# A chunked recurrence and its routing tail put in another order, with the scaling of the normalised tile on VectorE

## The diff under test

Of the seven tiles `rp` and the six tiles `rd` each set becomes one tile with the level as a dimension, and `put_apart` copies several levels in one operation, in two parts that stand in other places of ScalarE's program: the first after `keys`, the second at the head of the next step. `normed` moves to VectorE, as one multiplication and one addition with broadcast factors, at the head of the step; `tokens` moves there too. `hidden` makes the logits first. Half of the clearing at the start goes to GpSimd. In the tail the running totals of experts are replaced by one sum for each batch, with more matmuls in `ranks`; `choose_experts` is split; the row marks of the first batch are made by ScalarE, in two operations for each mark; and the table is made in two halves, one for each choice.

```diff
@@ -1013,12 +1013,12 @@
     rate = t["rate"]
-    rd = [sb(f"rd{l}", [P, COLS // 2]) if l else None for l in range(LEVELS)]
+    rd = sb("rd", [P, LEVELS - 1, COLS // 2])
     kq = [two(f"kq{l}", [P, COLS]) if l else None for l in range(LEVELS)]
...
     A = two("A", [P, HEADS, CH])
-    rp = [two(f"rp{l}", [P, Q, 2, HALF]) for l in range(LEVELS)]
+    rp = two("rp", [P, LEVELS, Q, 2, HALF])
     left, right = (sb(s, [P, Q, CH * 4]) for s in ("left", "right"))
@@ -1158,7 +1162,9 @@
                 pe.wait_ge(kq_ready, j + 1)
-                pe.wait_ge(spread_ready, j + 1)
+                pe.wait_ge(spread_ready, 2 * j + 1)
+            if b == 0 and u == 2:
+                pe.wait_ge(spread_ready, 2 * j + 2)
             if u == 0 and n:
@@ -1198,9 +1204,10 @@
             for kk in range(KC):
-                nc.tensor.matmul(ph, xT[:, kk, :], wmx[:, KC + kk, 0:D], start=(kk == 0), stop=(kk == KC - 1))
+                last = nc.tensor.matmul(plog, xT[:, kk, :], wmx[:, KC + kk, D:XD], start=(kk == 0), stop=(kk == KC - 1))
+            last.then_inc(logit_done, 1)
             for kk in range(KC):
-                last = nc.tensor.matmul(plog, xT[:, kk, :], wmx[:, KC + kk, D:XD], start=(kk == 0), stop=(kk == KC - 1))
+                last = nc.tensor.matmul(ph, xT[:, kk, :], wmx[:, KC + kk, 0:D], start=(kk == 0), stop=(kk == KC - 1))
             last.then_inc(h_done, 1)
@@ -1237,20 +1244,31 @@
             pe.wait_ge(both_ready, i + 1)
-            cols = slice(lo * E2, hi * E2)
-            nc.tensor.matmul(rank_p[i][:, cols], t["before"][:], both[:, lo:hi].rearrange("p n e -> p (n e)"), start=True,
-                             stop=False)
-            last = nc.tensor.matmul(rank_p[i][:, cols], t["ones"][:], cum[:, lo:hi].rearrange("p n e -> p (n e)"), start=False,
-                                    stop=True)
+            wide = lambda ap, n: ap.unsqueeze(1).to_broadcast([P, n, E2])
+            at = lambda a, b: rank_p[i][:, a * E2:b * E2]
+            earlier = lambda a: both[:, a:hi].rearrange("p n e -> p (n e)")
+            if lo:
+                nc.tensor.matmul(at(lo, hi).rearrange("p (n e) -> p n e", e=E2), t["ones"][:], wide(counted[:, i - 1], hi - lo),
+                                 start=True, stop=False)
+            else:
+                nc.tensor.matmul(at(0, 1), t["before"][:], both[:, 0], start=True, stop=True)
+            for n in range(lo, hi - 1):
+                nc.tensor.matmul(at(n + 1, hi).rearrange("p (n e) -> p n e", e=E2), t["ones"][:], wide(both[:, n], hi - n - 1),
+                                 start=(n == 0), stop=False)
+            first = lo if lo else 1
+            last = nc.tensor.matmul(at(first, hi), t["before"][:], earlier(first), start=False, stop=True)
             if hi == NT:
-                last = nc.tensor.matmul(total_p, t["ones"][:], cum[:, NT], start=True, stop=True)
+                last = nc.tensor.matmul(total_p, t["ones"][:], counted[:, i], start=True, stop=True)
             last.then_inc(rank_done, 1)
...
         def table():
-            for q in range(2 * NT):
-                if q % NT == 0:
-                    pe.wait_ge(slots_ready, q // NT + 1)
-                last = nc.tensor.matmul(table_p, in_row[:, q, :], in_slot[:, q, :], start=(q == 0), stop=(q == 2 * NT - 1))
+            pe.wait_ge(marks_ready, 1)
+            for kk in range(2):
+                pe.wait_ge(slots_ready, kk + 1)
+                for n in range(NT):
+                    q = kk * NT + n
+                    last = nc.tensor.matmul(table_p[:, kk * S2:(kk + 1) * S2], in_row[:, q, :], in_slot[:, q, :], start=(n == 0),
+                                            stop=(n == NT - 1))
             last.then_inc(table_done, 1)
@@ -1288,12 +1306,13 @@
         hidden(NT - 3)
+        turn_x(NT - 2)
+        hidden(NT - 2)
         turn_yn(NT - 1)
+        project(NT - 1)
         ranks(0)
-        project(NT - 1)
-        for n in (NT - 2, NT - 1):
-            turn_x(n)
-            hidden(n)
+        turn_x(NT - 1)
+        hidden(NT - 1)
         ranks(1)
@@ -1325,21 +1344,24 @@
-        def put_apart(c):
+        def put_apart(c, part):
             if not 0 <= c < NJ:
...
             par = c % 2
-            if c >= 2:
-                act.wait_ge(weights_done, 4 * (2 * c - 2))
+            if part == 0:
+                act.wait_ge(consts, 1)
+                act.wait_ge(right_ready, c + 1)
+                if c >= 2:
+                    act.wait_ge(weights_done, 4 * (2 * c - 2))
+                for h in range(2):
+                    hs = slice(HD * h, HD * h + HD)
+                    nc.scalar.activation(rp[par][hs, 0, :, h, :],
+                                         r[c][hs].rearrange("p (q n s) -> p q n s", q=Q, s=2)[:, :, :, 1], ACT.Copy)
+            some = slice(1, 4) if part == 0 else slice(4, LEVELS)
             for h in range(2):
                 hs = slice(HD * h, HD * h + HD)
-                nc.scalar.activation(rp[0][par][hs, :, h, :],
-                                     r[c][hs].rearrange("p (q n s) -> p q n s", q=Q, s=2)[:, :, :, 1], ACT.Copy)
-            act.wait_ge(right_ready, c + 1)
-            for l in range(1, LEVELS):
-                for h in range(2):
-                    hs = slice(HD * h, HD * h + HD)
-                    last = nc.scalar.activation(rp[l][par][hs, :, h, :], rd[l][hs].rearrange("p (q n) -> p q n", q=Q), ACT.Copy)
+                last = nc.scalar.activation(rp[par][hs, some, :, h, :],
+                                            rd[hs, some.start - 1:some.stop - 1].rearrange("p l (q n) -> p l q n", q=Q), ACT.Copy)
             last.then_inc(spread_ready, 1)
@@ -1369,16 +1391,18 @@
-        def normed(n):
-            b = n % B
-            act.wait_ge(off_ready, n + 1)
-            if n >= 2:
-                act.wait_ge(yn_turned, n - 1)
-            for h in range(HEADS):
-                hc = slice(h * HD, (h + 1) * HD)
-                ins = nc.scalar.activation(yn[b][:, hc], y1[b][:, hc], ACT.Identity,
-                                           scale=inv[b][:, h:h + 1], bias=off[b][:, h:h + 1])
-            ins.then_inc(yn_ready, 1)
+        def row_marks(lo, hi):
+            act.wait_ge(places_ready, 1)
+            for kk in range(2):
+                for n in range(lo, hi):
+                    last = nc.scalar.activation(gap[:, kk, n, :], t["row_no"][:], ACT.Abs, bias=away[:, kk, n:n + 1])
+            last.then_inc(gaps_ready, 1)
+            act.wait_ge(gaps_ready, 1)
+            for kk in range(2):
+                for n in range(lo, hi):
+                    last = nc.scalar.activation(in_row[:, kk * NT + n, :], gap[:, kk, n, :], ACT.Relu,
+                                                scale=t["minus_token"][:, n:n + 1], bias=t["token_no"][:, n:n + 1])
+            last.then_inc(marks_ready, 1)
@@ -1389,8 +1413,9 @@
                 act.wait_ge(set_up, 1)
-            if n >= 2:
-                normed(n - 2)
+                put_apart(0, 0)
+            if n % 2:
+                put_apart((n + 1) // 2, 1)
             factors(n, 0)
@@ -1398,20 +1423,22 @@
             factors(n, 1)
-            if n % 2 == 0:
-                put_apart(n // 2 + 1)
             if n >= 0:
                 keys(n)
-        normed(NT - 2)
+                if n % 2 == 0:
+                    put_apart(n // 2 + 1, 0)
         columns(NT - 2)
         x_columns(NT - 3)
-        normed(NT - 1)
+        x_columns(NT - 2)
         columns(NT - 1)
-        x_columns(NT - 2)
         x_columns(NT - 1)
+        row_marks(*BATCHES[0])
...
         steps = [0]
+        for l in range(1, LEVELS):
+            nc.gpsimd.memset(half(kq[l][1][:], 1 << l, 1), 0.0)
+        nc.gpsimd.memset(rp[1][:], 0.0)
         nc.gpsimd.memset(bonus_sel[:], 0.0).then_inc(pool_step, 1)
@@ -1561,6 +1588,18 @@
+        def normed(n):
+            b = n % B
+            heads = [P, HEADS, HD]
+            by_head = lambda ap: ap.rearrange("p (h j) -> p h j", j=HD)
+            dve.wait_ge(off_ready, n + 1)
+            if n >= 2:
+                dve.wait_ge(yn_turned, n - 1)
+            need(count(nc.vector.tensor_tensor(by_head(yn[b][:]), by_head(y1[b][:]), inv[b][:].unsqueeze(2).to_broadcast(heads),
+                                               ALU.mult)))
+            nc.vector.tensor_tensor(by_head(yn[b][:]), by_head(yn[b][:]), off[b][:].unsqueeze(2).to_broadcast(heads),
+                                    ALU.add).then_inc(yn_ready, 1)
+
         def residual(n):
@@ -1572,31 +1611,38 @@
+        def late_row(n):
+            dve.wait_ge(logit_done, n + 1)
+            need(count(router_row(n)))
+
         def tokens(n):
...
-        def choose_experts(i):
+        def choose_expert(i, kk):
             lo, hi = BATCHES[i]
             part, wide = slice(lo, hi), [P, hi - lo, E2]
-            for kk, (src, best) in enumerate(((logits, top), (sel, second))):
```

(114 more changed lines are left out.)

## The computation

```python
def step(S, inputs):                       # per head of 64
    rt, kt, vt, wt = inputs
    kv = kt[..., :, None] * vt[..., None, :]
    y = jnp.einsum('bhi,bhij->bhj', rt, S + u[None, :, :, None] * kv)
    S = wt[..., :, None] * S + kv
    return (S, y)
...
yn = ((y - mean) * jax.lax.rsqrt(var + LN_EPS)).reshape(b, t, c)
x = x + (yn * ln_w + ln_b) @ W_o
# second mixture: h = [u, x] @ weight_matrix; logits = h @ Wr + br; top 2 of 16 experts
```

## The kernel as it stood

| | before |
|---|---|
| median time (three runs) | 1075.52 us (1074.93 to 1078.7) |
| profiled execution, span | 1081.19 us, 1079.5 us |
| busy: TensorE, VectorE, ScalarE, GpSimd | 886.9, 412.0, 312.1, 252.3 us |
| 471 to 500 us: TensorE, VectorE, ScalarE busy; granted clock | 24.39, 16.47, 16.24 of 29 us; 0.88 |
| 600 to 655 us: the same | 45.81, 21.84, 17.76 of 55 us; 0.62 |
| 655 to 700 us (the tail): the same | 16.78, 35.37, 3.39 of 45 us; 0.54 |
| 710 to 1079 us (second mixture): the same | 343.89, 58.72, 102.32 of 369 us; 0.97 |

### Profiler output for the unedited kernel

The page is one execution under the profiler, slowest core; times in us unless marked ns, Lnnn a source line. Parts: engine busy times, 40 slices in busy tenths (PEclk is TensorE's granted clock), DMA queues, the critical chain, the costliest instruction groups (busy, mean ns, idle before and its releaser), DMA issues.

```text
span 1079.5 us, 15230 instructions
## 1 busy us (share of the span) xinstructions
PE 886.9 (82%) x4811; PEld 715.2 (66%) x4811; DVE 412.0 (38%) x1231; ACT 312.1 (29%) x855; POOL 252.3 (23%) x480
## 2 busy tenths in 40 slices
PE   6499999934999777787977785269999999999991
PEld 6356589822444446566766674269999999999990
DVE  0533234327674635655765447701111111111115
ACT  2011022200222444655445421012332332332230
POOL 1177012255200001212212211022222222222210
PEclk9999989966789978889988765579999999999996
DMA  8350079942100200000000000279999999999957
GB/s 270 115 200 34 0 247 347 356 135 78 39 1 0 60 0 2 0 6 11 11 5 11 11 11 10 103 283 346 346 337 336 345 341 339 356 342 339 344 193 243
DMA packets 76109, 176.83 MB, mean 164 GB/s; under 512 B 17967, under 2 KB 46978, under 8 KB 64034
## 3 DMA queue, kind: packets, MB, share of 16 engines
q1 hardware_dynamic: 64146, 148.38, 38.6%
q0 software_dynamic: 9744, 25.84, 6.7%
q10 hardware_dynamic: 2176, 2.10, 0.6%
HBM read 151.51 MB, written 24.77 MB: 163 GB/s over the span
## 4 chain that ended last, share of the span: by engine, by line
PE 42%; DVE 12%; ACT 6%; DMA 4%; issue 3%; POOL 1%; DVEq 0%; POOLq 0%; SPq 0%; ACTq 0%
PE b_yp L533 14%; PE b_hp L524 14%; ACT wkv_rp L1342 3%; PE wkv_pm L1152 3%; PE wkv_pa L1172 3%; DMA b_xr<-tokens,b_token 3%; DVE wkv_A L1511 2%; PE wkv_pk L1233 1%; PE wkv_pf L1201 1%; PE b_tp L513 1%; DVE wkv_state L1526 1%; PE wkv_py L1225 1%; DVE wkv_left L1622 1%; DVE wkv_stats L1551 1%; DVE wkv_rp L1676 1%
## 5 line engine op out<-in xcount | busy, mean ns | idle before, releaser
L524 PEld LDWEIGHTS b_hp<-b_xT,b_wa 128*128 128x128 f32 x1504 | 177.3, 194 | 4.1 <-issue 1.8
L524 PE MATMUL b_hp<-b_xT,b_wa 128*128 128x128 f32 x1504 | 177.8, 277 | 1.2 <-DVE b_xT L574 1.2
L563 ACT ACTIVATE b_hT<-b_hp,b_ba 128x128 f32<-128x128 f32 x376 | 102.3, 383 | 247.2 <-PE b_hp L524 247.2
L533 PE MATMUL b_yp<-b_wb,b_hT 128*128 128x256 f32 x752 | 169.9, 379 | 0.0
L533 PEld LDWEIGHTS b_yp<-b_wb,b_hT 128*128 128x128 f32 x752 | 139.3, 190 | 17.0
L623 POOL DMA_INDIRECT picked<-b_yo,b_dest x47 | 46.9, 997 | 249.5 <-DVE b_token L593 222.7
L1511 DVE COPY_PREDICATED wkv_A<-pick,wkv_pa 128x256 f32<-128x256 int32 x80 | 44.0, 550 | 103.0 <-PE wkv_pa L1172 101.4
L574 DVE COPY b_xT<-b_tp 128x256 f32<-128x256 f32 x47 | 20.0, 425 | 162.6 <-PE b_tp L513 162.6
L583 DVE TENSOR_TENSOR b_yo<-b_yp,b_bb 128x256 f32<-128x256 f32 x47 | 20.0, 425 | 146.7 <-PE b_yp L533 146.7
L1439 POOL TENSOR_TENSOR wkv_newton<-wkv_seed 128x4 f32<-128x4 f32 x48 | 14.3, 298 | 232.2 <-DVE wkv_seed L1562 229.7
L1152 PE MATMUL wkv_pm<-span,rate 128*128 128x512 f32 x128 | 65.0, 639 | 3.8 <-ACT wkv_left L1326 2.3
(11 more groups left out here) (281 smaller groups left out, 1310.0 us busy)
## 6 DMA issues: line engine op xcount, KB each, us to landing
b_wa<-in_W SPq DMA_DIRECT2D x47, 1024.0 KB
b_wb<-in_W SPq DMA_DIRECT2D x47, 1024.0 KB
a_wa<-in_W1e SPq DMA_DIRECT2D x39, 256.0 KB, 3.6
a_wb<-in_W2e SPq DMA_DIRECT2D x39, 256.0 KB, 4.4
b_bb<-in_b SPq DMA_DIRECT2D x47, 128.0 KB
rows<-zero SPq DMA_DIRECT2D x1, 4992.0 KB, 22.3
a_xr<-rows SPq DMA_DIRECT2D x39, 128.0 KB, 4.1
outs<-a_yo POOLq DMA_DIRECT2D x39, 128.0 KB, 4.0
```

The lines of the kernel that those rows point to most:

```text
L524: last = nc.tensor.matmul(hp[b % 2][:, c // 4, c % 4, :], wa[b][:, k, c * P:(c + 1) * P], xT[b][:, k, :], start=(k == 0), stop=(k == KC - 1))
L533: last = nc.tensor.matmul(yp[b % 2][:, 0:D], hT[b][:, c, :], wb[b][:, c, :], start=(c == 0), stop=(c == C - 1))
L563: last = nc.scalar.activation(hT[b][:, c, :], hp[b % 2][:, c // 4, c % 4, :], ACT.Relu, bias=ba[b][:, c:c + 1])
```

## A guess before measuring

It took a ring of TensorE and VectorE as each recurrence step, with two waits set by other engines' order; 27.6 + 10.7 + 4 + 8 - 4 = 46 us off gave 1029 us, 8 times in 10 between 1010 and 1047.

## Timing with the edit

Run time went down by 6.6%.

The changed kernel takes 1005.72 us (1003.0 to 1009.15, four runs) against 1076.07 us for the kernel before (1074.93 to 1078.7, four runs): a ratio of 0.9345, 95% interval 0.9311 to 0.9378. The profiled execution after has a span of 1007.5 us, that of before 1079.5 us.

A forecast was written before the change was run, and what follows sets the result against it.

The forecast's parts named there:

- the two waits: Recurrence: TensorE's waits for keys (27.6 us, counted as gone) and for the token tile's bank (21.4 us, half counted as gone).
- 4 us back for the scaling: Recurrence: two added VectorE operations a tile, 13.4 us in all, mostly hidden in VectorE's idle time; 4 us charged.
- the state: Recurrence: the next wait TensorE often meets once the bank is free, so only half of 21.4 us was counted.
- Half of the token addition's wait: Recurrence: half of the 21.4 us that the next token tile's transposes waited for VectorE to free their bank; 10.7 us.
- The keys' 27.6 us: Recurrence: state products' whole wait for keys copied after ScalarE's spreading, counted as gone with keys first and spreading split.
- The feared wait: Head of every step: VectorE behind GpSimd's root, the 27.6 us returning as waits for VectorE; 1094 us; slower 0.03.
- Start: Start of the kernel: half of 6.8 us of clearing moves to GpSimd; about 4 us off with the smaller tiles.
- Tail: Tail: 24 of 32 row marks leave VectorE, about 6 us off, and shorter running totals 2 us more.
- the risk that was named: Tail: ScalarE's 48 replacements for the row marks may hold the table back instead.

## Review

### Why the prediction was right in direction and too small

**The direction, and the two waits.** The prediction said that two waits of TensorE set the recurrence's pace, one for keys that ScalarE copied only after spreading a chunk, one for a bank that VectorE freed late in its step. That held. TensorE's waits for the keys fell from 27.6 to 1.4 us and for the bank from 21.4 to 2.2 us. The main cause of the 70 us is that these two waits are gone and that TensorE, without them, keeps its full clock: the 15 steps from the first to the last state products went from 232.8 to 181.2 us, 26.6 us of that by less idle time and 24.9 us by the same matmuls taking less time (granted clock 0.84 before, 0.96 after). On a chip where the kernel before took 1077.9 us, and the changed kernel would take about 1007 us by its ratio, the changed kernel with the spreading alone put back ahead of the keys took 1033.6 us, and with the token addition (VectorE's operation that reads and so frees that bank) alone put back behind the moments 1030.6 us. In the 15 steps each of the two cost about half in idle time (11.0 and 12.1 us) and half in slower matmuls (12.6 and 11.5 us).

**The step that failed: the clock had no term.** The sum priced each wait by idle time alone and put what the matmuls behind it lose at nothing. That missing term measured 24.9 us in the 15 steps and 1.1 us in the stretch from the first weights to the first state products, and the forecast was 24 us short. Where TensorE waited 3.77 us for the keys, four matmuls of the next weights then took 1.06 us, and behind no wait 0.61 us. That these are the two levels, 1.2 and 2.4 GHz, the granted clock shows: 1.00 in the changed kernel from 399 to 525 us, 0.50 in the last stretch of the steps before, from 639 to 652 us. When seven matmuls whose product nobody reads were put into each of six such waits of the kernel before, the granted clock of the steps rose from 0.84 to 0.93 and the kernel fell from 1077.9 to 1064.0 us, although the keys came no sooner. So the clock is a cost by itself. The Trainium skill, "TensorE: Matmul & The Clock Gate", section "Part 1: The HAM clock gate", says that the array's default is the low clock and that activity releases it; these rows, in which the clock falls behind waits and stays up where matmuls fill them, agree.

**The waits themselves were priced somewhat too high.** The prediction took 27.6 + 10.7 = 38.3 us for the two waits, and 4 us back for the scaling. TensorE's idle time fell by 26.6 us in the 15 steps and by 5.2 us in the stretch just ahead of them, 31.8 us in all with the scaling's cost in it. In the 15 steps the two waits lost 37.0 us, but TensorE's other idle time grew by 10.4 us. Half of the token addition's wait was about right as idle time (10.7 us against the 12.1 us that its put-back cost) and wrong as a price, as the same run lost 11.5 us more to slower matmuls. TensorE's longest waits in the changed kernel are at the first weights of a step (5.7 us, by the timeline for the spread rows), for VectorE's picks (3.2 us) and for the scaled tile (3.1 us), and not, as the prediction had it, for the state. The keys' 27.6 us stand near the 26 us that putting the spreading back cost, but this is luck: only 11.0 us of that is idle time in the steps, and 12.6 us is the clock.

**The keys needed more than their place.** The prediction counted on the keys' place together with a split spreading. Both are needed. With only the keys moved forward the kernel before went from 1079.2 to 1068.4 us: the spreading still took 6 us, and 21.4 us of waiting came up at the first weights of the next step. With the token addition moved as well, it took 1056.2 us; TensorE waited 28.5 us at those weights, and the 15 steps took 213.5 us. With the merged, split spreading too (the changed kernel with its scaling on ScalarE) they took 177.6 us, and that wait was 4.9 us. Three levels copied in one operation take 842 ns, where each alone took 414 ns, and the first half of the spreading is done at about 474.34 us (472.63 and half of 3.42 us), just ahead of the weights at 474.43 us. Whether the merging or the splitting does more is not shown.

**The scaling on VectorE: about right.** The prediction held that VectorE's idle time would hide most of 13.4 us, and charged 4 us. Back on ScalarE, with all else as changed, the kernel took 1001.4 us, some 6 us less, and the 15 steps 3.6 us less. It is no source of the gain. The feared wait is there (VectorE stands 14.8 us behind GpSimd's root), but TensorE waits only 3.1 us for the scaled tile in these steps.

**Start: mis-sized.** The forecast was 4 us, for clearing that moves to GpSimd. The stretch from the first masks of the recurrence to the first weights went from 32.4 to 24.2 us, a gain of 8.1. The first left keys start 7.1 us after the first masks instead of 12.6, since half of the clearing is on GpSimd, and the spreading ahead of the first weights takes 2.6 us instead of 6.0. This is read from the two traces; how much of the 8.1 us each does is not shown.

**Tail: mis-sized, and not by the risk that was named.** The forecast was 8 us, for row marks that leave VectorE and shorter running totals; the stretch from the last state products to the first gather of the second mixture gave 4.8 us. VectorE's busy time there fell by 7.0 us (39.40 to 32.36), but three new waits of 1.5 to 2.1 us each came with the new order (for the projected tile, the hidden row and GpSimd's root), and its idle time rose by 2.3 us. The prediction had named ScalarE's row marks as what might hold the table back. The timeline of the changed kernel's tail shows how near that is:

```profile
605.50 7.12 ACT L1398 ACTIVATE wkv_rfull<-row_no,wkv_away 128x128 f16<-128x128 f32 x24 [1.77 <-DVE wkv_away L1665]
...
612.65 9.33 ACT L1403 ACTIVATE wkv_left<-wkv_rfull,token_no,minus_token 128x128 f16<-128x128 f16 x24
...
619.88 1.79 DVE L1697 TENSOR_TENSOR wkv_right<-wkv_lr,slot_no 128x752 f16<-128x752 f32 x2
...
622.04 1.46 PE L1270 MATMUL wkv_pm<-wkv_right,wkv_left 128*128 128x47 f16 x32 [11.38 <-ACT wkv_left L1403]
```

The table waits 11.38 us, last for ScalarE's second set of 24 marks, which ends at 621.98 us. But VectorE's slots, which it needs as well, end only at 621.67 us (619.88 + 1.79). ScalarE's marks cost 0.3 us here, and a further gain on VectorE alone would run into them. With the scaling back on ScalarE this stretch took 42.2 us instead of 46.5.

Behind the recurrence the second mixture took 377.75 us before and 380.63 after, in one profile each. In three kernels that keep the old order of the tail it took 378.8 to 380.4 us, so that most of this loss is not shown to be the change's.

### What to carry to other kernels

Price a wait of TensorE by two terms: the idle time that is really saved once other waits have grown in its place, and what the matmuls behind it lose. For the second, compare the same group's time where it follows a wait and where it doesn't, and look at the stretch's granted clock. Here each of two waits, put back alone, cost 11 to 12 us of idle time and as much again in slower matmuls. When work is moved behind the operation that another engine waits for, ask who waits for the moved work next; here the order of the keys alone brought about 11 us, and much of the rest only once the moved work was shorter and its first half came first.

### What the runs showed of the hardware that was not expected

Forty-two useless matmuls made the kernel before 14 us faster (1064.0 us against 1077.9), because they held TensorE's granted clock up through waits that had been 3.8 to 5.2 us long: in the recurrence's steps it was 0.93 instead of 0.84.

ScalarE's price of a row mark was not foreseen: an operation on 128 columns took 387 ns with one factor per partition and 479 ns with two, against 343 ns for VectorE's one operation that made the whole mark. The Trainium skill, "ScalarE: Activation LUTs", section "What ACT_TABLE_LOAD costs", gives 186 ns + 0.833 ns a column, and about 93 ns for each per-partition operand; an estimate from these figures is 386 and 479 ns, and the trace agrees.
